# Gated cross-attention with a quantised feed-forward: the order of the first four query tiles on four engines

## The edit

GpSimd does tile 0's `normalise` and `low_half` ahead of the normalisation of x groups 2 and 3. ScalarE makes tile 0's high half between the values' jobs 3 and 4 (of 0 to 11) instead of behind them all. TensorE does the scores of tile 2 ahead of turning x groups 2 and 3. On ScalarE tile 2's high half and tile 3's exponentials now alternate part by part, and tile 3's high half now stands whole ahead of tile 4's exponentials, where they alternated. No operation is added or removed, and the queue's program is unchanged.

```diff
@@ gpsimd
+            normalise(0, 0)
+            low_half(0, 0)
             normalised(2)
             normalised(3)
-            normalise(0, 0)
-            low_half(0, 0)
             normalise(1, 1)
             low_half(1, 1)
@@ scalar
             projected(J_V, vT, 1.0, [1, 2])
-            values(range(0, 12))
+            values(range(0, 4))
             high_half(0, 0)
+            values(range(4, 12))
             exps(1, 1)
             affine(2)
             affine(3)
             high_half(1, 1)
             exps(2, 0)
-            high_half(2, 0, 1)
-            exps(3, 1)
+            for c in range(NB3):
+                high_half(2, 0, 1, [c])
+                exps(3, 1, [c])
             act.wait_ge(s_wready, 1)
...
-            halves_and_exps(4, 0, 1)
+            high_half(3, 1, 1)
+            exps(4, 0)
             centred(0, 0)
@@ tensor
             for p in range(2, len(VALUES) // 2):
                 value_pair(p)
+            pe.wait_ge(s_sub, 3 * 2)
+            scores(2, 0, NB3)
             for g in (2, 3):
                 for i in range(KD):
                     transposed_x(g, i)
-            pe.wait_ge(s_sub, 3 * 2)
-            scores(2, 0, NB3)
             for n in range(J_VT, JOBS):
                 was_read(n)
             scores(3, 0, 0)
```

## The computation

```python
# x: (2, 1024, 256), context: (2, 77, 256), 16 heads of 64, feed-forward width 704
def xattn(x, context):                      # x already layer-normalised once
    xn = layernorm(x) * ln_gamma + ln_beta
    q = (xn @ w_q) per head;  k, v = split(context @ w_kv) per head
    attn = softmax(q * SCALE @ k.T)         # 77 keys, 16 heads
    return (attn @ v -> (.., 1024)) @ w_out + b_out, times tanh(gate)
x = x + tanh(g_xattn) * xattn(layernorm(x), context)

def ffn(x):                                 # fake-quantised to integers of -128..127
    xq = quant(x, sigmoid(clip_x) * max|x| / 127)
    h = quant(silu(xq @ wq(w_gate).T) * (xq @ wq(w_up).T))
    return h @ wq(w_down).T
x = x + tanh(g_ffn) * ffn(layernorm(x))
```

## Where the time went without the edit

| | |
|---|---|
| time before, median of 3 | 202.02 us (201.45 to 203.85) |
| profiled execution: time, span | 201.29 us, 199.5 us |
| PE (matmul) busy | 182.6 us, 92% |
| DVE (VectorE) busy | 167.6 us, 84% |
| ACT (ScalarE) busy | 126.2 us, 63% |
| POOL (GpSimd) busy | 143.5 us, 72% |
| one part of `normalise` (L587, POOL), of `low_half` (L595, POOL) | 882 ns, 970 ns mean |
| one part of `high_half` (L730, ACT), of `exps` (L744, ACT) | 541 ns, 539 ns mean |
| granted TensorE clock over the span | 0.999 of full speed |
| 40 to 54 us: PE, DVE, ACT, POOL busy | 10.76, 12.60, 10.32, 11.77 of 14 us |
| 60 to 80 us: PE, DVE, ACT, POOL busy | 20.00, 18.95, 12.94, 16.54 of 20 us |
| 80 to 110 us: PE, DVE, ACT, POOL busy | 28.22, 27.73, 20.69, 27.91 of 30 us |

### Its profile

How to read it: one execution, slowest core, us unless ns; L and a number is a source line. 1 busy time by engine, 2 the same in 40 slices (tenths; PEclk the granted TensorE clock), 3 DMA queues, 4 the chain that set the end, 5 groups by cost and what they waited for, 6 DMA issues and landing times.

```text
span 199.5 us, 4002 instructions
## 1 busy us (share of the span) xinstructions
PE 182.6 (92%) x1327; PEld 127.4 (64%) x1330; DVE 167.6 (84%) x363; ACT 126.2 (63%) x262; POOL 143.5 (72%) x182
## 2 busy tenths in 40 slices
PE   5999899988699999799999999999998899988990
PEld 2878479574486677477757775768883544434880
DVE  0068999979989899979899998899957789988982
ACT  3139639389253875668639857677533899983900
POOL 4025704999596798999988997789830957785794
PEclk9999999999999999999999999999999999999999
DMA  5999980039987679997498899656690000000056
GB/s 122 341 358 388 325 238 2 5 66 179 182 159 141 128 137 201 234 210 154 87 141 199 206 203 178 95 113 133 118 264 22 5 0 0 0 3 2 9 191 220
DMA packets 65828, 28.72 MB, mean 144 GB/s; under 512 B 56177, under 2 KB 63505, under 8 KB 65809
## 3 DMA queue, kind: packets, MB, share of 16 engines
q1 hardware_dynamic: 65077, 28.48, 62.2%
q10 hardware_dynamic: 732, 0.01, 0.2%
HBM read 8.81 MB, written 2.10 MB: 55 GB/s over the span
## 4 chain that ended last, share of the span: by engine, by line
PE 44%; DVE 16%; DMA 15%; ACT 10%; POOL 7%; issue 6%; SPq 1%; POOLq 0%; ACTq 0%; DVEq 0%
PE bank L1370 18%; PE bank L1356 12%; DMA PT<-area 9%; DMA x_sb<-in_x_dram 6%; POOL M L685 4%; PE bank L1522 4%; ACT area L697 4%; PE bank L1445 3%; DVE st L927 2%; DVE M L1063 2%; POOL Ssb L587 2%; DVE area L1050 2%; DVE Ssb L959 2%; DVE area L1209 1%; ACT Ssb L744 1%
## 5 line engine op out<-in xcount | busy, mean ns | idle before, releaser
L1356 PE MATMUL bank<-M,xnT 128*128 128x385 f16 (+1 forms) x288 | 52.6, 337 | 1.6 <-ACT area L697 0.9
L1370 PE MATMUL bank<-VW,PT 128*128 128x256 f16 (+1 forms) x420 | 47.9, 272 | 4.0 <-DMA PT<-area 2.1
L1370 PEld LDWEIGHTS bank<-VW,PT 128*128 128x128 f16 (+1 forms) x420 | 40.6, 98 | 11.6 <-issue 6.1
L587 POOL TENSOR_TENSOR Ssb<-Ssb,rs 128x385 f32<-128x385 f32 (+1 forms) x46 | 39.3, 882 | 9.7 <-DVE rs L975 9.7
L595 POOL TENSOR_TENSOR area<-Ssb,area 128x385 f16<-128x385 f32 (+1 forms) x45 | 42.5, 970 | 1.8 <-ACT area L730 1.8
L1356 PEld LDWEIGHTS bank<-M,xnT 128*128 128x128 f16 x288 | 27.9, 98 | 23.0 <-issue 1.3
L730 ACT ACTIVATE area<-Ssb 128x385 f16<-128x385 f32 (+1 forms) x45 | 23.9, 541 | 20.6 <-POOL Ssb L587 20.3
L744 ACT ACTIVATE Ssb<-Ssb 128x385 f32<-128x385 f32 (+1 forms) x48 | 25.0, 539 | 7.5 <-DVE Ssb L959 7.5
L952 DVE TENSOR_REDUCE mx<-bank 128x5 f32<-128x385 f32 (+1 forms) x48 | 26.8, 571 | 3.0 <-PE bank L1356 3.0
L959 DVE TENSOR_TENSOR Ssb<-bank,mx 128x385 f32<-128x385 f32 (+1 forms) x48 | 26.3, 575 | 0.0
L1522 PE MATMUL bank<-xnT,wT 128*128 128x512 bf16 (+1 forms) x93 | 19.5, 380 | 0.7 <-ACT xnT L877 0.6
(11 more groups left out here) (143 smaller groups left out, 295.7 us busy)
## 6 DMA issues: line engine op xcount, KB each, us to landing
area<-blank SPq DMA_DIRECT2D x5, 512.0 KB, 4.6
x_sb<-in_x_dram SPq DMA_DIRECT2D x4, 512.0 KB, 12.6
out_dram<-M SPq DMA_DIRECT2D x6, 256.0 KB, 2.5
Ssb<-blank SPq DMA_DIRECT2D x1, 1280.0 KB, 6.3
area<-in_L_xattn_w_q_dram SPq DMA_DIRECT2D x1, 1024.0 KB, 10.3
area<-in_L_xattn_w_kv_dram SPq DMA_DIRECT2D x1, 1024.0 KB, 13.3
area<-in_L_xattn_w_out_dram SPq DMA_DIRECT2D x1, 1024.0 KB, 16.7
wdf<-in_L_ffn_w_down_dram SPq DMA_DIRECT2D x1, 704.0 KB, 6.8
```

Of the source, the lines that this page charges most:

```text
L587: pool.tensor_tensor(v, v, wide(rs, par, c), ALU.mult).then_inc(s_norm, 1)
L1356: ins = pe.matmul(banks[base + c][:, 0:HB[c] * KEYS], xnT[:, a, kd, bass.ds(i * P, P)], rhs, start=k == 0, stop=k == 3 * KD - 1)
L1370: ins = pe.matmul(banks[6 + par][:, 0:D], PT[0:n, par, a, j, :], rhs, start=a + j + m == 0, stop=a == 1 and j == JB - 1)
```

## A guess before measuring

The prediction took the first attention's start to set the end, TensorE being full behind it. Tile 3's scores ending at 53.2 put attention near 53.3, 0.3 us gained; forecast 201.6 us, 0.4 below before, range 200.4 to 202.8.

## Timing with the edit

The edit saved 0.62% of the run time.

The changed kernel takes 200.51 us (median of 14 runs, 199.82 to 201.56), the kernel before 201.98 us in the same runs. The ratio is 0.9938, with an interval of 0.992 to 0.9956: a gain of about 1.25 us (0.6% of 201.98; by the interval 0.9 to 1.6 us), clear of noise and inside 2%. The two medians are 1.47 us apart; the argument goes by the ratio. The profiled execution took 200.51 us, its span is 198.7 us.

The account below looks back on a forecast made before the run.

Parts of the forecast that it names:

- the attention's start sets the end: TensorE, first attention onward: full (20.00 of 20 us busy between 60 and 80), so its start, 53.60 before, mostly sets the end.
- the queue held the attention back before: SyncE's queue before: TensorE stood 1.86 us ahead of the attention; tile 0's low half was turned only at 50.51.
- The forecast for the queue: Queue, tile 0's turns: without the 3.1 us hold but starting about 1.1 later, some 2 us earlier, near 51.5.
- the queue's gain is cut short by tile 3's scores: TensorE ahead of the first attention: tile 3's scores run 49.9 to 53.2, so attention begins near 53.3, 0.3 us gained.
- the length of that chain: Value products end near 43.1, tile 2's scores 46.4, ScalarE's reads 49.8, tile 3's scores 53.2; attention near 53.3.
- The high half on ScalarE: ScalarE, ahead of the values' jobs 4 to 11: moves them back by 1.1 us.
- the reordered pairs on ScalarE give at most some tenths: ScalarE, two reordered pairs: waits change by under a microsecond, TensorE is full behind them; at most some tenths gained.
- VectorE keeps its times: VectorE, which ran without a break from 46.6 to 49.6 before: keeps about its times.
- The feared way to slower: Turns and reads of x in series (four times about 0.55 + 0.70): attention near 54.8, time 203.2 us.

## Looking back

### Why the prediction was right in direction and range, and too small in size

Forecast were 201.6 us (200.4 to 202.8), a gain of 0.4 us; measured were 200.51 us and a gain of about 1.25 us (ratio 0.9938, interval 0.992 to 0.9956).

**The main cause.** The gain is TensorE starting the first attention earlier. Counted from GpSimd's last memset ahead of the changed work, the mark (36.69 us before, 37.34 after; the loads' scatter makes the difference), attention starts at 16.91 us before and 15.71 after: 1.20 us earlier, beside a timed gain of 1.25. Two chains lead to it, and both had to become shorter: the DMA transposes on SyncE's queue (tile 0's probabilities and four parts of VW), and TensorE's own chain of value products, scores of tile 2, turning of x, scores of tile 3. With the order of tile 2's scores changed alone, the kernel took 202.21 us (ratio 1.000): tile 3's scores were early, and TensorE stood 1.73 us for the queue. With tile 0's probabilities moved alone it took 204.97 us (ratio 1.0148): the queue was early, but the turning of x stood 1.69 and 1.05 us for GpSimd's normalisation, ahead of both tiles' scores, and behind these waits the granted TensorE clock was 0.50 for over 3 us. The clock cost about 1.7 us of the 3.0, an estimate from the same matmuls at either clock; without it attention would have started about where it did before. The order of two tiles' operations on ScalarE, the third part of the change, gave none of the 1.20 us: without it attention started at 15.72.

**That the attention's start sets the end: right for this change, but not by itself.** The prediction had TensorE full behind it. That holds from 60 to 80 us; later TensorE waits for turned probabilities, 2.1 us in all before and 2.1 us after, so the gain passes through. In the chain of waits tile 4's scores start 1.20 us earlier by the mark, and the attention near 124 us 1.38 us earlier. What the prediction left out is tile 1's turned probabilities, which must have landed 3.3 us behind the first attention's start. With only the order of operations on ScalarE changed, the first attention started 1.0 us earlier (15.90) because a DMA landed sooner, but TensorE then waited 0.75 us for tile 1's turn, and tile 4's scores started at 23.54 against 23.63 before. The changed kernel moves that turn too: it is issued at 51.10 and lands 4.1 us later, near 55.2, about 1.1 us ahead of its use.

**That the queue held the attention back before: right, with the wrong transpose named.** The prediction named tile 0's low half, issued at 50.51. What it waited for was the last part of VW, issued just ahead of it. Before, timeline of the queue, and the landing of that DMA:

```profile
49.06 1.40 SPq L488 DMA_TRANSPOSE VW<-area  x1
```
```profile
DMA to landing us min/median/max: 4.4/4.4/4.4
```

It landed near 53.5 and attention started at 53.60. Tile 0's low half landed 4.4 us behind 50.51, near 54.9, and is wanted only 20 matmuls into the attention. The last part of VW bound in two more traces: with tile 2's scores moved alone it landed near 54.2 and attention started at 54.31; with only ScalarE's order changed, near 53.3 and 53.32. After, timeline of the queue, and the landing:

```profile
47.70 1.38 SPq L488 DMA_TRANSPOSE VW<-area  x1
```
```profile
DMA to landing us min/median/max: 3.5/3.5/3.5
```

It landed near 51.2, 1.8 us ahead of the attention. The forecast for the queue, 2 us earlier, held for the issue: by the mark it moved from 12.37 to 10.36. The landing moved by 2.9 us, since it took 3.5 us and not 4.4.

**That the queue's gain is cut short by tile 3's scores: right.** Attention follows those scores without idle time. In the changed kernel with tile 0's high half made four value jobs later (203.38 us, ratio 1.0104), tile 3's scores slid 1.5 us and attention slid the same 1.5 us.

**The term that was mis-sized is the length of that chain, by 0.9 us.** The prediction delayed the last value products by the time of the high half and added up the products, tile 2's scores, the turns, ScalarE's reads and tile 3's scores. Attention was put at 53.3; with the 0.65 us by which the trace after runs late taken off, it started at 52.4. Two parts make this up:
- The high half on ScalarE was taken to delay the value products by its whole 1.1 us. ScalarE's reads did move by 0.87 us by the mark (2.19 to 3.06), but TensorE's last value products by only 0.55 us (3.59 to 4.14). Between them stands VectorE. Before, it came straight from tile 1's subtractions to those values, at 39.66, 0.78 us behind ScalarE's first read; after, it stood idle 0.45 us for them and began 0.46 us behind that read (40.40, 40.86). The slack swallowed the difference, 0.32 us.
- Matmul groups were added up by their lengths. From start to start a tile's scores take 3.14 to 3.15 us, not 3.30, and the last value products 1.66, not 1.73. From the start of those products to the attention the sum was 11.9 us (41.4 to 53.3); the trace has 11.57 (41.48 to 53.05). Those 0.3 us and the 0.55 by which 1.1 was too much make the 0.9 us. The Trainium skill, "Perfetto Trace Analysis", section "Tensor Engine Instruction (MATMUL, LD_WEIGHTS)", says that the end of a TensorE instruction in a profile is estimated and not observed; the trace agrees so far as a score group of 3.31 us (43.14) ends behind the start of the turns (46.29) that follow it on the same engine.

**That the reordered pairs on ScalarE give at most some tenths: right.** Alone they took 202.05 us (ratio 1.0018, interval 0.9987 to 1.0048). The change without them took 200.87 us (0.9946, interval 0.9922 to 0.9971) and started tile 4's scores 22.44 us behind the mark, against 22.43 with them. Alone they win 0.13% at most by that interval; whether they add a tenth or two of a microsecond stays open.

**That VectorE keeps its times:** nearly; its maxima of tile 2 start 9.89 us behind the mark before and 9.45 after.

**The feared way to slower**, turns and reads of x in series, didn't come: the four reads took 2.78 us behind a start 0.70 us into the turning.

### What to carry to other kernels

Where two chains end at one instruction, moving one of them forward shows nothing or costs time, until the other is moved too, and behind that instruction the next one's inputs can bind in turn; judge such moves together, and name for each engine what its moved work now stands in front of. Put a delay through every engine between its cause and the place where it counts, since slack in between (VectorE here) may swallow part of it (here 0.32 of 0.87 us), and add matmul groups from start to start. Before two traces are compared in absolute times, take a mark behind the loads and ahead of the change: here the loads' scatter, 0.65 us, was half of the effect.

### What the runs showed that was not expected

Short gaps on TensorE can cost twice. With tile 0's probabilities moved alone, waits of 1.20, 1.69 and 1.05 us within 7 us were followed by a granted clock of 0.50 (1.2 GHz) from about 47.0 to 50.4 us, which cost 1.15 us on two tiles' scores and about 0.5 us on the turns ahead of them. In the changed kernel, with waits of 1.21 us ahead of 41.48 and 1.71 us ahead of 49.91, the clock stayed at 1.00. It isn't certain to fall either: in the trace of the changed kernel with tile 0's high half four value jobs later, waits of 1.00, 1.06 and 1.25 us within 6 us left it at 1.00.

Equal DMA transposes on the same queue, the four parts of VW, landed between 3.4 and 5.3 us behind their issue in the trace of before: the third part of VW, issued at 47.33, took 5.3 us, and after the change, issued at 45.87, no more than 3.7 us.
